# Sorting correlation rows: 256-wide merges on TensorE for all keys, in 64-row tiles

### What is the reference?

```python
def _L0_conv_ref(x):                       # x: layer-normalised, (4, 64, 64, 256)
    x3 = x.reshape(B, M, F)                # M = 4096, F = 256
    corr = jnp.einsum('bmf,bnf->bmn', x3, x3) / F
    s = -jnp.sort(-corr, axis=-1)
    ranks = jnp.round(jnp.linspace(1.0, M - 1, 256)).astype(jnp.int32)
    pooled = jnp.take(s, ranks, axis=-1)
    return pooled.reshape(B, H, W, 256)

x = x + _L0_conv_ref(_ln_c(x))
t = _to_tokens(x)
t = t + _L0_ffn_ref(_ln_t(t), ...)         # graph attention chooses 2 of 4 experts
# an expert: hh = gelu(x @ W1[ei] + b1[ei]); out += g * (hh @ W2[ei] + b2[ei])
```

### What does the change do?

All eight units of a pair go through the same 36 ticks, so that TensorE delivers runs of 256 for all keys and VectorE begins at the merge of 256; its separate start on a quarter of the keys, and the stage that brought both parts together, are gone. Every layer of the network becomes a "tile" tick: which wires share a row block and a bank is chosen ahead of time, and where the arrangement has to change, each of the four input blocks goes to two places, as two products of 64 rows and 32 columns (eight products of 64x32, each of 512 columns, in five layers of a unit). A pair has then 288 ticks: 272 tile ticks in place of 222 (40 of them with 32 columns), no full ones in place of 18, no swapped ones in place of 16. On VectorE the residual follows stage 1 of the wider sort and the normalisation stage 6; the deviation on ScalarE stands 6 half ticks after a pair's first wires in place of 33. The output bias of the experts is split into three bf16 pieces once, at the start, and added by one bf16 product over 68 rows in place of a float32 product over 4.

```diff
+PLACES = [(h, k) for h in range(2) for k in range(2)]
+WAYS = []
+for orders in itertools.product(itertools.permutations(range(4)), repeat=2):
+    for banks in itertools.product(range(2), repeat=4):
+        way = {}
+        for h in range(2):
+            for n, (k, t) in enumerate(PLACES):
+                c = orders[h][n]
+                way[h, k, t] = (c, banks[c] if h == 0 else 1 - banks[c])
+        WAYS.append(way)
...
+def moved(blocks, before, tick, old, way):
+    masks, layer = tick.masks, tick.layer
+    cells = {}
+    matrices, moves = {}, []
+    for h, k in PLACES:
+        rows = blocks[h, k]
+        wires = {w for m in rows for w in m[1:]}
+        mine = in_rows(layer, wires)
+        if way is None:
+            parts = [(k, h, mine)]
         else:
-            f, g = inside if how == "full" else inside[::-1]
-            values = (0, 1) if block is not no_block else (0,)
-            m = [matrix(before, [x for r in range(2) for x in in_rows(before, (f, g), (r, c))],
-                        [x for r in values for x in in_rows(layer, (block, g), (r, c))],
-                        layer == halving(2 * WIRES, WIRES)) for c in range(2)]
-            inside = (block, g)
-        assert all((x == m[0]).all() for x in m)
-        if how == "tile":
-            out.append(np.concatenate([m[0], m[0]]))
-        elif how == "swapped":
-            out.append(np.concatenate([np.concatenate([m[0][r:r + HALF]] * 2) for r in (0, HALF)], 1))
-        else:
-            out.append(m[0])
-        before = layer
-    return out, before, inside
-LAYERS = [[(side + a, side + z) for side in (0, WIRES) for a, z in layer] for layer in layers()]
-UP_TO_32 = len(LAYERS) - 7
-SORT_PLAN = ([("corr", LAYERS[0], by_64)] + [("tile", x, by_64) for x in LAYERS[1:UP_TO_32]]
-             + [("swapped", LAYERS[UP_TO_32], by_bit0)] + [("tile", x, by_bit0) for x in LAYERS[UP_TO_32 + 1:-2]])
-LAST_PLAN = [("tile", LAYERS[-2], by_bit0), ("swapped", LAYERS[-1], no_block)]
-MERGE_PLAN = ([("full", LAYERS[-2], by_bit3), ("tile", LAYERS[-1], by_bit3),
-               ("full", halving(256, 128), by_low)] + [("tile", halving(256, k), by_low) for k in (64, 32, 16)]
-              + [("full", halving(256, 8), by_side)] + [("tile", halving(256, k), by_side) for k in (4, 2)]
-              + [("swapped", halving(256, 1), no_block)])
-SORT_NET, SORTED_16, INSIDE = plan_matrices(SORT_PLAN, None, None)
-LAST_NET = plan_matrices(LAST_PLAN, SORTED_16, INSIDE)[0]
-MERGE_NET = plan_matrices(MERGE_PLAN, SORTED_16, INSIDE)[0]
-WIRES_NET = matrix(LAYERS[-1], in_rows(LAYERS[-1], (no_block, by_side), (0, 0)), [(1, w, w) for w in range(WIRES)],
-                   False)
-NETS = SORT_NET + [WIRES_NET] + LAST_NET + MERGE_NET
-NET_AT = [sum(m.shape[1] for m in NETS[:n]) for n in range(len(NETS) + 1)]
+            t = [m for m in masks if m not in old][0]
+            parts = [way[h, k, v] + (part,) for v, part in enumerate(by_label(mine, t))]
+        matrices[h, k] = np.concatenate([matrix(before, rows, part, layer == MEET) for _, _, part in parts], 1)
+        at = 0
+        for c, bank, part in parts:
+            moves.append((h, k, at, len(part), c * len(part), bank))
+            cells[c, bank] = part
+            at += len(part)
+    if way is None:
+        new = cells
+    else:
+        new = {(half, bank): cells[2 * half, bank] + cells[2 * half + 1, bank] for half, bank in PLACES}
+    one = all((matrices[h, 0] == matrices[h, 1]).all() for h in range(2))
+    net = [np.concatenate([matrices[0, k], matrices[1, k]]) for k in range(1 if one else 2)]
+    products = [(h, k, at + (0 if one else k * HALF), width, to, bank) for h, k, at, width, to, bank in moves]
+    return new, np.concatenate(net, 1), products
...
+B1, B3 = 2, 8
+PLAIN_AT_64 = (B6, SIDE_BIT)
+LATER_64 = (B6 + B1, SIDE_BIT)
+LATER_128 = (B3, SIDE_BIT)
+CROSS_SIDES = (B3, B1)
+ACROSS_LOW = (SIDE_BIT, B1)
+SORT_PLAN = ([(x, PLAIN_AT_64) for x in LAYERS[1:SORT32 + 5]] + [(LAYERS[SORT32 + 5], LATER_64)]
+             + [(x, LATER_64) for x in LAYERS[SORT32 + 6:SORT32 + 10]]
+             + [(x, LATER_128) for x in LAYERS[SORT32 + 10:-1]])
+MERGE_PLAN = ([(LAYERS[-1], CROSS_SIDES), (MEET, CROSS_SIDES)] + [(halving(256, k), CROSS_SIDES) for k in (64, 32)]
+              + [(halving(256, k), ACROSS_LOW) for k in (16, 8)]
+              + [(halving(256, k), PLAIN_AT_64) for k in (4, 2, 1)])
+ROWS_16, CORR_NET = start_blocks()
+SORTED, SORT_TICKS = plan_of(SORT_PLAN, ROWS_16, PLAIN_AT_64, LAYERS[0], False)
+MERGED_ROWS, MERGE_TICKS = plan_of(MERGE_PLAN, SORTED, LATER_128, LAYERS[-2], True)
...
+def ticks_of_net(done, meet=None):
+    return [("tile", [(h, k, at + first, width, to, bank) for h, k, at, width, to, bank in products], n == meet)
+            for n, (net, products) in enumerate(done) for first in [net_of(net)]]
+CORR_AT = net_of(CORR_NET)
+SORT_PART = [("corr", CORR_AT, False)] + ticks_of_net(SORT_TICKS)
+TICKS = SORT_PART + ticks_of_net(MERGE_TICKS, 1) + [
+    ("wires", (net_of(MERGED_WIRES_NET), MERGED_WIRES_NET.shape[1] // WIRES), False)]
...
-MERGED_UNITS = 6
-PLAIN_UNITS = UNITS - MERGED_UNITS
-LO = MERGED_UNITS * UNIT_KEYS
...
-    out, p = [], WIRES
+    out, p = [], 2 * WIRES
...
-    b2s = sb("b2s", [EXPERTS, D], F32)
+    b2s = sb("b2s", [B2_ROWS, D], BF16)
+    b2_pick = sb("b2_pick", [B2_ROWS, EXPERTS], BF16)
...
+            for piece in range(3):
+                mine = slice(32 * piece, 32 * piece + EXPERTS)
+                t.then(nc.vector.tensor_copy(b2_bf[rows, :], b2_in[rows, :]))
+                t.then(nc.vector.tensor_copy(b.b2s[mine, :], b2_bf[mine, :]))
+                t.then(nc.vector.tensor_tensor(b2_in[rows, :], b2_in[rows, :], b2_bf[rows, :], ALU.subtract))
...
-    ADD_AT, NORM_AT = 4, 8
-    DEV_AT, TURN_AT, TABLE_AT, EXPERT_AT, EXPERT_APART = 33, 54, 60, 69, 45
+    ADD_AT, NORM_AT = 1, 6
+    DEV_AT, TURN_AT, TABLE_AT, EXPERT_AT, EXPERT_APART = 6, 54, 60, 69, 45
...
                 elif how == "tile":
-                    for q in range(2):
-                        rr = slice(q * HALF, (q + 1) * HALF)
-                        for m in range(2):
-                            last = nc.tensor.matmul(psum[m * HALF:(m + 1) * HALF, 2 * s + q, :],
-                                                    b.net[rr, at:at + HALF], flat[rr, m * BANK:(m + 1) * BANK],
-                                                    start=True, stop=True)
-                elif how == "swapped":
-                    for q in range(2):
-                        for m in range(2):
-                            mm = slice(m * HALF, (m + 1) * HALF)
-                            last = nc.tensor.matmul(bank[:, m, :], b.net[mm, at + q * WIRES:at + (q + 1) * WIRES],
-                                                    flat[mm, q * BANK:(q + 1) * BANK], start=(q == 0), stop=(q == 1))
-                elif how == "full":
-                    for m in range(2):
-                        last = nc.tensor.matmul(bank[:, m, :], b.net[:, at:at + WIRES], flat[:, m * BANK:(m + 1) * BANK],
-                                                start=True, stop=True)
+                    for half, chunk, first, width, to, to_bank in at:
+                        rr = slice(half * HALF, (half + 1) * HALF)
+                        last = nc.tensor.matmul(bank[to:to + width, to_bank, :], b.net[rr, first:first + width],
+                                                flat[rr, chunk * BANK:(chunk + 1) * BANK], start=True, stop=True)
                 else:
+                    turn = lambda m: at[0] + (m // 2 * WIRES if at[1] == 2 else 0)
                     for g in range(2):
                         for m in range(UNIT_GROUPS):
-                            place = m % 2 * 2 + m // 2 if u >= PLAIN_UNITS else m
+                            place = m % 2 * 2 + m // 2
                             last = nc.tensor.matmul(bank[:, g, place * WIRES:(place + 1) * WIRES],
-                                                    z[s][:, m, g * P:(g + 1) * P], b.net[:, at:at + WIRES],
+                                                    z[s][:, m, g * P:(g + 1) * P],
+                                                    b.net[:, turn(m):turn(m) + WIRES],
                                                     start=True, stop=True)
                 last.then_inc(fe_ready[s], 1)
...
-                    last = nc.tensor.matmul(psum[:, 6 + g, 0:D], b.ident[0:EXPERTS, e:e + 1].broadcast_to([EXPERTS, P]),
+                    last = nc.tensor.matmul(psum[:, 6 + g, 0:D], b.b2_pick[:, e:e + 1].broadcast_to([B2_ROWS, P]),
...
-                    whole = edge if s < FIRST_MERGE else 2 * M
                     for h in range(2):
-                        here = slice(h * whole // 2, (h + 1) * whole // 2)
+                        here = slice(h * M, (h + 1) * M)
...
-                            across = (p, k) in ((1024, 1024), (1024, 512)) or s == FIRST_MERGE
```

(225 more changed lines are left out.)

6 lines of the change are left out of this document (1 added, 5 removed).

### What does the profiler show before the change?

One profiled execution on the slowest core, in us unless ns is written; L12 is line 12 of the kernel. 1 busy time (PEld: TensorE's weight loads), 2 busy tenths in 40 slices (PEclk: granted clock), 3 DMA queues, 4 the chain that ended last, 5 costly groups with the idle time before them and its releaser, 6 DMA issues. The chain is left out here.

```text
span 28823.5 us, 446711 instructions
## 1 busy us (share of the span) xinstructions
PE 25296.1 (88%) x169039; PEld 11558.3 (40%) x169200; DVE 25018.0 (87%) x23980; ACT 19548.3 (68%) x25707; POOL 1940.5 (7%) x1536
## 2 busy tenths in 40 slices
PE   2788589999999999999999999999999999973473
PEld 2443234444444444444444444444444444433473
DVE  8865489999999999999999999999999999995435
ACT  1676367777777777777777777777777777754720
POOL 0005820000000000000000000000000000003500
PEclk6899799999999999999999999999999999986655
DMA  2000000000000000000000000000000000001104
GB/s 91 10 16 3 4 6 6 6 6 6 6 12 6 6 6 6 6 6 6 12 6 6 6 6 6 6 6 12 6 6 6 6 6 6 6 7 14 15 11 144
DMA packets 409540, 373.08 MB, mean 13 GB/s; under 512 B 185724, under 2 KB 367488, under 8 KB 405696
## 3 DMA queue, kind: packets, MB, share of 16 engines
q1 hardware_dynamic: 340482, 312.73, 3.4%
q0 software_dynamic: 49024, 10.52, 0.4%
q10 hardware_dynamic: 17984, 21.50, 0.2%
HBM read 188.89 MB, written 155.66 MB: 12 GB/s over the span
## 5 line engine op out<-in xcount | busy, mean ns | idle before, releaser
L1601 ACT ACTIVATE z<-psum 128x1024 f32<-128x1024 f32 x10684 | 10781.9, 1052 | 2504.5 <-PE psum L1328 1467.4
L1500 DVE TENSOR_TENSOR arena<-arena 128x1024 f32<-128x1024 f32 (+17 forms) x5824 | 10455.1, 1795 | 456.8 <-ACT arena L1597 409.7
L1501 DVE TENSOR_TENSOR arena<-arena 128x1024 f32<-128x1024 f32 (+17 forms) x5824 | 10454.1, 1795 | 0.0
L1328 PE MATMUL psum<-z,net 64*64 64x512 f32 x75904 | 9589.6, 601 | 385.1 <-ACT z L1601 253.4
L1601 ACT ACTIVATE cst<-psum 128x1024 f32<-128x1024 f32 x5316 | 5595.6, 1053 | 1133.1 <-PE psum L1328 704.2
L1328 PE MATMUL psum<-cst,net 64*64 64x512 f32 x37760 | 5053.2, 602 | 115.9 <-ACT cst L1601 71.2
L1328 PEld LDWEIGHTS psum<-z,net 64*64 64x64 f32 x75904 | 2556.0, 131 | 5698.5 <-issue 5585.5
L1328 PEld LDWEIGHTS psum<-cst,net 64*64 64x64 f32 x37760 | 1271.2, 132 | 2745.5 <-issue 2693.7
L1321 PE MATMUL psum<-rows,arena 128*128 128x256 f32 x8192 | 2000.0, 399 | 415.4 <-ACT arena L1597 360.2
L1860 POOL DMA_INDIRECT arena<-table_d,arena x752 | 762.3, 1014 | 22864.6 <-DVE arena L1784 22644.0
L1321 PEld LDWEIGHTS psum<-rows,arena 128*128 128x128 f32 x8192 | 1585.7, 198 | 1025.0 <-issue 644.8
(11 more groups left out here) (253 smaller groups left out, 18773.3 us busy)
## 6 DMA issues: line engine op xcount, KB each, us to landing
y_d<-ys SPq DMA_DIRECT2D x256, 256.0 KB
arena<-y_d SPq DMA_DIRECT2D x64, 1024.0 KB, 5.5
arena<-in_x SPq DMA_DIRECT2D x34, 512.0 KB, 5.1
x<-in_x SPq DMA_DIRECT2D x65, 256.0 KB
xnt_d<-arena SPq DMA_DIRECT2D x32, 512.0 KB, 3.1
hk_d<-arena SPq DMA_DIRECT2D x32, 512.0 KB, 4.3
arena<-hk_d SPq DMA_DIRECT2D x4, 4096.0 KB, 12.6
rows<-xnt_d SPq DMA_DIRECT2D x64, 256.0 KB
```

The source lines that it names most:

```text
L1328: last = nc.tensor.matmul(psum[m * HALF:(m + 1) * HALF, 2 * s + q, :], b.net[rr, at:at + HALF], flat[rr, m * BANK:(m + 1) * BANK], start=T ...
L1500: nc.vector.tensor_tensor(hi_out, hi_in, lo_in, ALU.max)
L1501: return nc.vector.tensor_tensor(lo_out, hi_in, lo_in, ALU.min)
L1601: last = nc.scalar.activation(flat, bank, ACT.Abs)
```

### How long did it take before?

| | |
|---|---|
| median of 3 runs | 28,808.9 us (28,764.4 to 28,906.4) |
| the profiled execution: own time, span | 28,825.2 us, 28,823.5 us |
| PE, DVE, ACT busy in the span | 25,296.1, 25,018.0, 19,548.3 us |
| from 10,000 to 15,000 us: PE, DVE, ACT busy | 4,915.93, 4,766.68, 3,784.53 us |
| granted TensorE clock there | 0.99 |
| share of the DMA engines there | 0.02 |

### What was expected?

TensorE was taken to set the pace: 357 us busy a pair become 336, plus 2 to 5 for 32-column layers and 2 for stalls, 340 to 342; times 63 about 1,430 us less, so 27,350 us, range 27,000 to 28,100.

### Did it help?

Run time went down by 3.3%.

The kernel after takes 27,851.3 us (median of 10, 27,724.7 to 27,979.8) against 28,790.1 us before (10 runs, 28,703.6 to 28,926.1): a ratio of 0.967, interval 0.965 to 0.970, 939 us less. The forecast of 27,350 us was 500 us too low; the measured time lies inside its range of 27,000 to 28,100 us. The profiled execution of after took 27,760.3 us.

The account below looks back on a forecast made before the run.

Parts of the forecast that it names:

- VectorE and TensorE both set the pace: Kernel before, 10,000 to 20,000 us: TensorE busy 98% and VectorE 95% of the stretch, both pacing the pair.
- the 15 less of the wait: VectorE's 15 us a pair standing before the reciprocal for ScalarE's deviation, claimed to go with deviation earlier and normalisation later.
- VectorE falls to about 331 us a pair and TensorE paces: VectorE loses narrow stages and its deviation wait, falling to about 331 us a pair; TensorE then sets the pace.
- the forecast of 18 for the narrow stages: VectorE's eight stages of width 128 on a quarter of the keys go, claimed to save 18 us a pair.
- TensorE falls by 21 us to 336, and 2 to 5 come back for the 32 columns: TensorE's busy 357 us a pair become 336; forty layers of 32 columns, with doubled matmuls and loads, add 2 to 5.
- The bias: Bias work on TensorE, claimed to fall from 5.6 to perhaps 1.4 us a pair.
- ScalarE's work: ScalarE gets 16 more evacuations a pair, claimed to add about 16 us and stay below TensorE and VectorE.
- Remaining stalls 2 us: Allowance of 2 us a pair for stalls left, added to TensorE's busy time and the cost of 32-column layers.
- The saving of 22 to 23 us a pair: Pair of token tiles, claimed to fall from 363.6 us to 340 to 342 us.
- Times 63: The saving per pair multiplied by 63 to about 1,430 us, the rest of the program hardly changing.
- Slower, because the 64x32 products don't run side by side: Rival, one chance in eight: such a layer costs 1.99 us, 40 us come back, pair about 378 us, kernel 29,700 us.

### Why was the prediction right, and 500 us low?

The kernel is faster by 939 us (ratio 0.967), and the main cause is TensorE's layers. In the steady stretch of 54 pairs of token tiles a pair fell from 362.2 to 343.6 us, while TensorE was busy 98% of the time before and 99% after. Its work fell from 355.8 to 339.5 us a pair: 34 layers of full or 64x128 products, 1.96 to 1.99 us each, went, and 50 layers of small products at 1.0 to 1.1 us came, with more keys merged by them. With the five re-arranging layers of each unit issued as full 128x128 products and all else as after (its output isn't sorted), a pair took 373.1 us and the kernel 29,861 us, slower than before.

- "VectorE and TensorE both set the pace" was right. With the deviation moved in the kernel before, a pair took 357.1 us, 5.1 less, and not the 15 less of the wait, because TensorE's 354 us of work came next. With the eight narrow vector stages put back in the kernel after, a pair took 347.6 us, 4.0 more, VectorE busy 99.4%. With the deviation late as well it took 385.7 us: 346 us busy and 38 us waiting, more than the 15 us of the kernel before, because the next pair's wires stood behind nine vector stages there and not behind one. From the kernel before over the first two of these runs to the kernel after, the 18.6 us are 5.1 from the wait, 9.5 from TensorE's work and 4.0 from the narrow stages.
- The order matters. Moving the deviation in the kernel before took 581 us off the whole time, 284 of them by the start of pair 8; but the kernel after keeps its gain without that move: with the old positions of residual, normalisation and deviation it took 27,770.9 us and 342.7 us a pair, and VectorE waited only 2.7 us a pair for the deviation. So most of that wait goes without the move; that the longer first stages take it away is the likely reason, and no run tried it by itself.
- "VectorE falls to about 331 us a pair and TensorE paces" was right: VectorE was busy 327.1 us, 18.4 less, as the forecast of 18 for the narrow stages had it, and waited 16 us a pair for the wires.
- "TensorE falls by 21 us to 336, and 2 to 5 come back for the 32 columns" was right: it fell by 16.3 us to 339.5. With 64 columns in the same layers (output not sorted) a pair took 340.2 in place of 343.6 us, so the 32 columns cost 3.4 us. The bias gave 3.4 us, not 4.2. ScalarE's work rose by 10.4 us, not 16.
- "Remaining stalls 2 us" was too small: the pace is 4.1 us above TensorE's busy time. The forecast's saving of 1,430 us goes with a pair at 340.9 us; 343.6 were measured, and these 2.7 us are 170 us at 63 pairs. (The forecast's own terms, 336 and 2 to 5 and 2, make 340 to 343 us, not 340 to 342.)
- The saving of 22 to 23 us a pair was also taken from too long a pair: 363.6 us, a count of GELUs to the nearest half pair. From the start of pair 8 to that of pair 62 it is 362.2 us. These 1.4 us were another 88 us.
- "Times 63" failed too. Seven pairs at the new pace would have saved 130 us before pair 8 starts; it starts 7 us later than in the kernel before, so 137 us are missing. That stretch loses hundreds of microseconds while GpSimd scatters, and not the same amount in each kernel. Behind the start of pair 62 the saving is 69 us, 32 more than its two pairs.
- 170 + 88 + 137 - 32 = 363 us are, but for rounding, what lies between the forecast saving of 1,430 and the 1,065 us between the two profiled executions; the medians lie another 126 us closer together.
- "Slower, because the 64x32 products don't run side by side" didn't come: such a layer took 1.11 us, where four 64x64 products take 1.01 and a full layer 1.96. The one chance in eight given to it doesn't fit the 0.10 given to slower as a whole.

### What carries over to other kernels?

Where two engines are level, price each relief down to the other engine's time only: 15 us of waiting and 18 us of work on VectorE were worth 5.1 and 4.0 us a pair here. A float32 layer that also has to re-arrange blocks can be cut into eight products of 64 rows and 32 columns, at 1.11 us here against 1.01 us for a layer of 64x64 products and 1.96 us for a full one. Measure the period of a loop from the start of one round to the start of another, over whole rounds: a count of records between two fixed times was off by up to 0.7 us a pair here, which made a saving of 18.6 us look like 17.6. Multiply the saving only by the rounds that really run at that pace.

### What did the runs show of the hardware that was not expected?

While GpSimd issues its scatter (768 indirect DMAs, between about 2,410 and 3,760 us in the kernel after), the other engines nearly stop for whole stretches. The windows of after, two inside the scatter and one behind it (PE, PEld, DVE, ACT, POOL, clock, DMA share, GB/s), and ScalarE's waits from 3,200 to 3,400 us:

```profile
2500.00:2600.00 100.00, 97.25 (x881) 37.41 (x888) 100.00 (x52) 86.65 (x95) 85.67 (x48) 1.00 0.02 1
3200.00:3300.00 100.00, 7.91 (x40) 1.25 (x40) 0.00 (x0) 4.09 (x4) 73.24 (x77) 0.50 0.02 2
4200.00:4300.00 100.00, 98.85 (x824) 38.16 (x824) 100.00 (x52) 81.08 (x94) 0.00 (x0) 1.00 0.02 6
```

```profile
ACT cst L1671 <- remote: 86.5, 3, 43.8
ACT z L1671 <- remote: 85.5, 4, 21.4
ACT z L1671 <- issue: 21.4, 1, 21.4
```

From 3,200 to 3,300 us ScalarE executes 4 instructions in place of 94, with waits of 21 or 44 us, while the DMA engines are busy 2% of the time; the granted TensorE clock is 0.50 there, that is 1.2 GHz, and back at 1.00 behind it. From 2,500 to 2,600 us GpSimd scatters too and TensorE, VectorE and ScalarE don't stop; GpSimd then executes 48 instructions in 100 us, and 77 while the others stand.

Pair 8 starts at 5,019.9 us in the kernel before, with the deviation moved there at 4,735.7, in the kernel after at 5,026.4, with the old positions at 5,190.1: up to 454 us lie between kernels whose steady pace differs by 4%. Part of this goes with the program and not with the single run: the slowest of the four runs with the deviation moved (28,291.1 us) is 444 us below the fastest of the seven beside it of the kernel before (28,735.2 us), and the 54 pairs and all that follows them explain only 325 us of that by the two profiles. What holds the engines is open, and so is what in a program sets the place and the length of the stop.
